# Attention scores from unsplit fp32 queries and keys, two heads side by side on TensorE

## The edit

Queries and keys are copied once, as fp32, from the bank in which they were transposed; ScalarE's rounded copies and VectorE's subtractions go, and VectorE makes the copies. A query bank holds two heads, the even one on rows 0 to 63 and the odd one on rows 64 to 127, and stays so; the keys of each head are stored on both halves. The scores of two units (same pair, same query tile) are issued together: one fp32 matmul of 64 rows each, on row groups 0 to 63 and 64 to 127, into two banks. They come in even units, ahead of the transposes, for units u + 2 and u + 3, where before each came three units ahead. The pair waits for the exponentials of unit u, whose bank it needs. The tensors keep their sizes; the second halves of the new ones are unused.

```diff
--- before.py
+++ after.py
@@ -97,11 +97,11 @@
 
         return (nc.sbuf_base + 31) // 32 * 32
 
-    q_stack, k_stack, at_stack = [], [], []
+    q_pair, k_stack, at_stack = [], [], []
     for i in range(2):
         at_stack.append(next_tensor())
-        q_stack.append(sb(f"q_stack{i}", [P, NQ, S], F32R))
-        k_stack.append(sb(f"k_stack{i}", [P, NKV, 2, S], F32R))
+        q_pair.append(sb(f"q_pair{i}", [P, 2, PAIRS, S]))
+        k_stack.append(sb(f"k_stack{i}", [P, NKV, 2, S]))
     at_wqkv = next_tensor()
     wqkv_hi = sb("wqkv_hi", [P, QKV], F32R)
     wqkv_lo = sb("wqkv_lo", [P, QKV], F32R)
@@ -255,7 +255,6 @@
     xt_hi_done = sem("xt_hi_done")
     roped = sem("roped")
     rope_sum = sem("rope_sum")
-    stacked_hi = sem("stacked_hi")
     stacked = sem("stacked")
 
     post_pe = sem("post_pe")
@@ -588,22 +587,6 @@
             act.wait_ge(prep_pe, c.nth(PREP_PE, 1))
             nc.scalar.activation(xt_hi[:], ps_prep[:], ACT.Copy).then_inc(xt_hi_done, 1)
 
-        def stack_hi(c, j, n):
-            tt, col = tile_and_columns(n)
-            cols = slice(tt * P, tt * P + P)
-            act.wait_ge(prep_pe, c.nth(PREP_PE, 1 + j + 1))
-            bank = prep_bank(c, ("turn", n))
-            for s in range(2):
-                rows = slice(s * HD, s * HD + HD)
-                if col < 2:
-                    src = bank[rows, :].rearrange("p (h t) -> p h t", h=4)
-                    last = nc.scalar.activation(q_stack[c.parity][0:HD, 8 * col + s:8 * col + 8:2, cols], src, ACT.Copy)
-                else:
-                    src = bank[rows, 0:2 * P].rearrange("p (h t) -> p h t", h=2)
-                    for d in range(2):
-                        last = nc.scalar.activation(k_stack[c.parity][d * HD:d * HD + HD, s:NKV:2, 0, cols], src, ACT.Copy)
-                last.then_inc(stacked_hi, 1)
-
         def exp(b, u):
             head, qt = unit(u)
             act.wait_ge(maxed, b.nth(UNITS, u + 1))
@@ -687,10 +670,6 @@
                     copy_y(b.plus(-1))
                 if left and u == PREP_X:
                     x_hi(b.plus(1))
-                if left and u in job_at:
-                    j, job = job_at[u]
-                    if job[0] == "turn":
-                        stack_hi(b.plus(1), j, job[1])
                 if not left and u == A_BIAS:
                     act.wait_ge(set_pe2, 1)
                     nc.scalar.activation(bias_cols[:], ps_prep[:, 0:CHUNKS + ES], ACT.Copy).then_inc(set_act2, 1)
@@ -740,12 +719,9 @@
                     dst = dst.rearrange("p (h e i) -> p h e i", e=2, i=HALF)
                 last = nc.scalar.activation(dst, src, ACT.Copy, scale=QK_SCALE if n < 2 else 1.0)
             last.then_inc(set_act, 1)
-        for n in range(PROJ):
-            if n == 1:
-                act.wait_ge(set_pe, 5)
-                nc.scalar.activation(wo_fold[:, 0, :], ps_out[:], ACT.Copy)
-                nc.scalar.activation(wo_fold[:, 1, :], ps_post[:], ACT.Copy).then_inc(set_act, 1)
-            stack_hi(Batch(0), job_of["turn", n], n)
+        act.wait_ge(set_pe, 5)
+        nc.scalar.activation(wo_fold[:, 0, :], ps_out[:], ACT.Copy)
+        nc.scalar.activation(wo_fold[:, 1, :], ps_post[:], ACT.Copy).then_inc(set_act, 1)
         exp(Batch(0), 0)
         exp(Batch(0), 1)
         slots(act, slot)
@@ -809,29 +785,26 @@
             nc.vector.tensor_tensor(rope_s[r][:, 0:width].rearrange("p (h i) -> p h i", i=HALF), src, sn,
                                     ALU.mult).then_inc(roped, 1)
 
-        def stack_lo(c, n):
+        def stack(c, j, n):
             tt, col = tile_and_columns(n)
             cols = slice(tt * P, tt * P + P)
             bank = prep_bank(c, ("turn", n))
-            for s in range(2):
-                dve.wait_ge(stacked_hi, c.nth(2 * PROJ, 2 * n + s + 1))
-                rows = slice(s * HD, s * HD + HD)
-                if col < 2:
-                    heads = q_stack[c.parity][:, 8 * col + s:8 * col + 8:2, cols]
-                    src = bank[rows, :].rearrange("p (h t) -> p h t", h=4)
-                    last = nc.vector.tensor_tensor(heads[HD:2 * HD], src, heads[0:HD].bitcast(F32), ALU.subtract)
-                else:
-                    src = bank[rows, 0:2 * P].rearrange("p (h t) -> p h t", h=2)
+            dve.wait_ge(prep_pe, c.nth(PREP_PE, 1 + j + 1))
+            if col < 2:
+                last = nc.vector.tensor_copy(q_pair[c.parity][:, 0, 4 * col:4 * col + 4, cols],
+                                             bank[:].rearrange("p (h t) -> p h t", h=4))
+            else:
+                for s in range(2):
+                    src = bank[s * HD:s * HD + HD, 0:2 * P].rearrange("p (h t) -> p h t", h=2)
                     for d in range(2):
-                        heads = k_stack[c.parity][d * HD:d * HD + HD, s:NKV:2, :, cols]
-                        last = nc.vector.tensor_tensor(heads[:, :, 1, :], src, heads[:, :, 0, :].bitcast(F32), ALU.subtract)
+                        last = nc.vector.tensor_copy(k_stack[c.parity][d * HD:d * HD + HD, s:NKV:2, 0, cols], src)
             last.then_inc(stacked, 1)
 
         def do_job(c, j, job):
             if job[0] == "proj":
                 rope_products(c, j, job[1])
             else:
-                stack_lo(c, job[1])
+                stack(c, j, job[1])
 
         def maxima(b, u):
             dve.wait_ge(scored, b.nth(UNITS, u + 1))
@@ -1012,10 +985,12 @@
 
         def slot(b, left=0, first=False):
             for u in range(UNITS):
-                if u + 3 < UNITS:
-                    maxima(b, u + 3)
-                elif left:
-                    maxima(b.plus(1), u + 3 - UNITS)
+                if u % 2 == 0:
+                    for v in (u + 2, u + 3):
+                        if v < UNITS:
+                            maxima(b, v)
+                        elif left:
+                            maxima(b.plus(1), v - UNITS)
                 if left and u == PREP_STATS:
                     norm_x(b.plus(1))
                 if left and u == PREP_NORM:
@@ -1076,13 +1051,13 @@
             if n < PROJ:
                 rope_products(c, job_of["proj", n], n)
             if n >= 2:
-                stack_lo(c, n - 2)
+                stack(c, job_of["turn", n - 2], n - 2)
         dve.wait_ge(set_act, 5)
         nc.vector.tensor_copy(wo_hi[:].rearrange("p (a c) d -> p a (c d)", a=2), wo_fold).then_inc(set_dve, 1)
         dve.wait_ge(set_dve, 8)
         nc.vector.tensor_tensor(wo_lo[:].rearrange("p (a c) d -> p a (c d)", a=2), wo_fold,
                                 wo_hi[:].rearrange("p (a c) d -> p a (c d)", a=2).bitcast(F32), ALU.subtract).then_inc(set_dve, 1)
-        for u in range(3):
+        for u in range(2):
             maxima(c, u)
         slots(dve, slot)
         a = Batch(NB - 1)
@@ -1148,21 +1123,23 @@
                 last.then_inc(prep_pe, 1)
 
         def scores(b, u, left=1):
-            head, qt = unit(u)
+
+            pair, qt = unit(u)[0] // 2, unit(u)[1]
             if u == 0:
                 pe.wait_ge(stacked, b.nth(PROJ, PROJ))
-            before = before_in_bank(u) + 1
-            if u == UNITS - 1:
+            if u == UNITS - 2:
                 if left:
                     pe.wait_ge(stacked, b.nth(PROJ, 2 * PROJ))
                 else:
                     pe.wait_ge(route_dve, ROUTE)
-            elif b.has(UNITS, before):
-                pe.wait_ge(exped, b.nth(UNITS, before))
-            out = bank_of(u)
-            q = q_stack[b.parity][:, head, qt * P:(qt + 1) * P]
-            mm(out[:], q, k_stack[b.parity][:, head // 4, 0, :], start=True, stop=False)
-            mm(out[:], q, k_stack[b.parity][:, head // 4, 1, :], start=False, stop=True).then_inc(scored, 1)
+                pe.wait_ge(exped, b.nth(UNITS, before_in_bank(u) + 1))
+            elif b.has(UNITS, before_in_bank(u + 1) + 1):
+                pe.wait_ge(exped, b.nth(UNITS, before_in_bank(u + 1) + 1))
+            q, k = q_pair[b.parity], k_stack[b.parity]
+            for odd in range(2):
+                rows = slice(odd * HD, odd * HD + HD)
+                mm(bank_of(u + odd)[:], q[rows, 0, pair, qt * P:(qt + 1) * P], k[rows, pair // 2, 0, :],
+                   start=True, stop=True).then_inc(scored, 1)
 
         def turn_probs(b, u):
             pe.wait_ge(exped, b.nth(UNITS, u + 1))
@@ -1277,11 +1254,12 @@
 
         def slot(b, left=0, first=False):
             for u in range(UNITS):
+                if u % 2 == 0:
+                    if u + 2 < UNITS:
+                        scores(b, u + 2, left)
+                    elif left:
+                        scores(b.plus(1), 0)
                 turn_probs(b, u)
-                if u + 3 < UNITS:
-                    scores(b, u + 3, left)
-                elif left:
-                    scores(b.plus(1), u + 3 - UNITS)
                 if u >= 4 or not first:
                     for k in ATTEND_AT.get(u % 4, ()):
```

(3 more changed lines are left out.)

## What the kernel has to compute

```python
def layer(x, ...):                      # x: (16, 512, 128) fp32
    x = x + _layernorm(attention(_layernorm(x)))
    x = x + _layernorm(experts(_layernorm(x)))
    return x

def attention(x, ...):                  # NQ, NKV, HD, RANK = 16, 4, 64, 8
    q = _lora_proj(x, Wq, qA, qB)       # x @ W.T + x @ A.T @ Bm.T * 2, then (b, 16, s, 64)
    k = _lora_proj(x, Wk, kA, kB)       # (b, 4, s, 64)
    v = _lora_proj(x, Wv, vA, vB)
    q, k = _rope(q, cos_h, sin_h), _rope(k, cos_h, sin_h)
    k, v = jnp.repeat(k, 4, axis=1), jnp.repeat(v, 4, axis=1)
    attn = softmax(einsum('bhqd,bhkd->bhqk', q, k) / sqrt(64))
    out = einsum('bhqk,bhkd->bhqd', attn, v)
    return _lora_proj(out.transpose(0, 2, 1, 3).reshape(b, s, 1024), Wo, oA, oB)

def experts(x, ...):                    # 64 experts of width 32, top 8 of the router's softmax,
    ...                                 # silu; two shared experts of width 256
```

## The kernel as it stood

| what | value |
|---|---|
| time, median of 3 runs | 2676.8 us (2671.06 to 2679.74) |
| span of the profiled execution | 2685.1 us (no separate time of it was given) |
| TensorE matmul busy (PE) | 2538.3 us, 95% |
| TensorE weight load (PEld) | 1774.5 us, 66% |
| VectorE (DVE) | 1961.7 us, 73% |
| ScalarE (ACT) | 2069.4 us, 77% |
| GpSimd (POOL) | 911.2 us, 34% |
| mean granted TensorE clock | 0.981 of full speed |

### One profiled run, no edit

One profiled execution on the slowest core, in us unless ns is written; L12 is line 12 of the kernel. 1 busy time (PEld: TensorE's weight loads), 2 busy tenths in 40 slices (PEclk: granted clock), 3 DMA queues, 4 the chain that ended last, 5 costly groups with the idle time before them and its releaser, 6 DMA issues.

```text
span 2685.1 us, 50444 instructions
## 1 busy us (share of the span) xinstructions
PE 2538.3 (95%) x14782; PEld 1774.5 (66%) x14782; DVE 1961.7 (73%) x3810; ACT 2069.4 (77%) x4491; POOL 911.2 (34%) x969
## 2 busy tenths in 40 slices
PE   7899999999999999999999999999998888888887
PEld 5666666666666666666666666666656667666666
DVE  4778777777878777777878777777766667676765
ACT  2797888979788887979788887979756666666666
POOL 1113132221313122121313222131236666666666
PEclk9899999999999999999999999999989999999999
DMA  1000000000000000000000000001000000000000
GB/s 37 5 1 13 9 5 9 5 10 5 9 10 9 9 5 10 5 9 6 13 9 5 10 5 9 9 1 44 17 9 13 17 19 23 12 23 16 20 20 20
DMA packets 58841, 32.81 MB, mean 12 GB/s; under 512 B 3830, under 2 KB 57892, under 8 KB 58588
## 3 DMA queue, kind: packets, MB, share of 16 engines
q1 hardware_dynamic: 56796, 28.38, 3.8%
q10 hardware_dynamic: 1792, 1.36, 0.2%
HBM read 21.34 MB, written 8.39 MB: 11 GB/s over the span
## 4 chain that ended last, share of the span: by engine, by line
PE 71%; issue 11%; DVE 7%; ACT 5%; POOL 3%; DVEq 2%; POOLq 0%; ACTq 0%; DMA 0%; SPq 0%
PE ps_turned L1172 17%; PE ps_out L1183 16%; PE ps_scores L1165 7%; PE ps_scores L1164 7%; POOL gated_lo L528 2%; DVE neg_max L840 2%; PE ps_prep L1147 2%; PE ps_post L1204 2%; PE ps_post L1210 2%; ACT probs L612 2%; PE ps_prep L1142 1%; PE ps_prep L1141 1%; PE ps_prep L1143 1%; PE ps_post L1211 1%; PE ps_post L1212 1%
## 5 line engine op out<-in xcount | busy, mean ns | idle before, releaser
L840 DVE TENSOR_REDUCE neg_max<-ps_scores 128x1 f32<-128x512 f32 x1008 | 689.2, 688 | 319.4 <-PE ps_scores L1165 309.1
L612 ACT ACTIVATE probs<-ps_scores,neg_max 128x512 f32<-128x512 f32 x1008 | 696.3, 691 | 183.6 <-DVE neg_max L840 161.6
L622 ACT ACTIVATE probs_t<-ps_turned 128x512 f32<-128x512 f32 x1024 | 611.7, 597 | 66.2 <-PE ps_turned L1172 64.5
L1172 PE MATMUL ps_turned<-ident,probs 128*128 128x128 f32 x4096 | 644.0, 280 | 11.8 <-issue 6.4
L1172 PEld LDWEIGHTS ps_turned<-ident,probs 128*128 128x128 f32 x4096 | 464.8, 141 | 237.8 <-issue 149.3
L1183 PE MATMUL ps_out<-probs_t,v_sb 128*64 128x256 f32 x4096 | 556.3, 392 | 0.2
L528 POOL TENSOR_TENSOR gated_lo<-gated,gated_hi 128x512 fp32r<-128x512 f32 x320 | 419.5, 1321 | 216.9 <-ACT gated_hi L663 200.9
L1164 PE MATMUL ps_scores<-k_stack,q_stack 128*128 128x512 f32 x1008 | 480.8, 477 | 2.1 <-DVE q_stack L822 2.1
L1183 PEld LDWEIGHTS ps_out<-probs_t,v_sb 128*64 128x64 f32 x4096 | 249.0, 136 | 259.8 <-issue 157.9
L514 POOL TENSOR_TENSOR rope_c<-rope_c,rope_s 128x256 f32<-128x256 f32 (+1 forms) x192 | 127.7, 665 | 828.0 <-DVE rope_s L809 828.0
L1165 PE MATMUL ps_scores<-k_stack,q_stack 128*128 128x512 f32 x1008 | 398.3, 395 | 0.0
(11 more groups left out here) (185 smaller groups left out, 3989.5 us busy)
## 6 DMA issues: line engine op xcount, KB each, us to landing
x_in<-in_L_attn_x_dram SPq DMA_DIRECT2D x16, 256.0 KB, 3.1
x_again<-in_L_attn_x_dram SPq DMA_DIRECT2D x16, 256.0 KB, 3.2
x_after_attention<-x SPq DMA_DIRECT2D x16, 256.0 KB, 2.3
x_in<-x_after_attention SPq DMA_DIRECT2D x16, 256.0 KB, 2.9
xe_again<-x_after_attention SPq DMA_DIRECT2D x16, 256.0 KB, 3.1
out_dram<-out_sb SPq DMA_DIRECT2D x16, 256.0 KB, 2.3
probs_t<-in_L_attn_Wq_dram ACTq DMA_DIRECT2D x1, 512.0 KB
probs_t<-in_L_attn_Wo_dram ACTq DMA_DIRECT2D x1, 512.0 KB, 8.0
```

What stands on the lines that cost most here:

```text
L612: nc.scalar.activation(probs[:, u % 4, :], bank_of(u)[:], ACT.Exp, bias=neg_max[:, u % 4:u % 4 + 1], accum_out=sums[b.parity][:, qt, head: ...
L622: nc.scalar.activation(probs_t[g % 2][:, u % 2, :, qo:qo + P], ps_turned[u % 2][:].rearrange("p (k q) -> p k q", k=4), ACT.Copy).then_inc( ...
L840: nc.vector.reduce_max(neg_max[:, u % 4:u % 4 + 1], bank_of(u)[:], AX_X, negate=True).then_inc(maxed, 1)
L1172: last = turn(ps_turned[u % 2][:, k * P:(k + 1) * P], probs[:, u % 4, k * P:(k + 1) * P], ident[:])
```

## On the chip

Run time went up by 3.5%.

The changed kernel took 2771.9 us (median of 4; 2766.2 to 2779.0) against 2678.3 us before (2671.1 to 2685.6): ratio 1.0349, 95% interval 1.0321 to 1.0376, so 3.5% slower. It stands inside the predicted 2690 to 2840 us, 29 us above the predicted 2743. The profiled execution took 2766.2 us, with a span of 2764.4 us.

The account below looks back on a forecast made before the run. The prediction took TensorE to bound the attention stage: +46 us for score pairs, +10 for transposes and +10 for stalls made +66 us, 2743 us. Its range was 2690 to 2840 us, with slower at 0.80.

Parts of the forecast that it names:

- TensorE bounds the stage: Attention stage: TensorE is the bound, busy 1640 of 1650 us at full clock, with ScalarE at 1396 and VectorE at 1262.
- An fp32 matmul of 512 columns costs two instructions of 0.43 to 0.44 us, and two heads run side by side: Attention scores: one 512-column fp32 instruction takes 0.44 us, a head's two 0.88, and two heads on row groups 0.88 a pair.
- The pair takes 1.03 us, 0.09 more than before: Attention scores: 0.88 us plus 0.15 of entry into another array shape, against 0.94 before; +46 us over 512 pairs.
- The transposes newly pay 0.15 us in a few pairs, +10 us: Transposes behind the scores: four pairs a batch, following the output projection, newly pay 0.15 us; +10 us.
- Shorter lead, +10 us of stalls: Attention units without preparation jobs: scores two units ahead instead of three bring some 10 us of TensorE stalls.
- What ScalarE and VectorE lose gives nothing: Query and key copies (142 us of query copies on ScalarE) and VectorE's subtractions lie off the path; removing them saves nothing.
- The faster kernel that the forecast set against its own (2646 us): Attention scores: entry hidden under weight loads, pair 0.88 us, 0.06 us saved 512 times, 2646 us; faster was given 0.13.

## Afterwards

### Why the prediction held, and where its terms were off

The main cause of the loss of 94 us is the form of the matmuls: 64-row fp32 work pays for one more change of the array's shape than 128-row work. With the changed order and the cheap copies (queries and keys copied once by VectorE, not split), but each head's scores as two 128-row fp32r matmuls of the shape and cost of before, the kernel took 2707.8 us; with one 64-row fp32 matmul a head it took 2771.9 us. That is 64 us. The order costs the rest and more: with cheap copies and the old matmuls, pairs two units ahead took 2707.8 us and single heads three units ahead 2666.6 us, 41 us. The cheap copies give 14 us back in the old order (2680.6 to 2666.6). 64 + 41 - 14 = 91. The shares hold for this way of taking the change apart: while queries and keys are still split, the order alone cost 84 us.

The time forecast, 2743 us, was 66 us more than before: +46 for the pairs, +10 for the transposes, +10 for stalls. By the traces these terms measured 54, 12 and about 30, and the set-up, which the forecast had at nothing, gave back 8: 88 us, where the medians lie 94 us apart. So the stalls came to 20 us more than forecast, and it was luck that the unforeseen 8 us of the set-up went the other way.

Step by step:

- **TensorE bounds the stage: right.** It is busy 118.86 of 119.10 us of a batch before and 122.87 of 124.20 after.
- **An fp32 matmul of 512 columns costs two instructions of 0.43 to 0.44 us, and two heads run side by side: right.** The pair takes 0.86 us behind the 48-row matmul, the one that spreads the inverse row sums. With both heads put on one row group it took 1.72 us there, and the kernel 3199 us.
- **The pair takes 1.03 us, 0.09 more than before: nearly right.** Predicted were 0.88 us and an entry of 0.15; measured were 0.86 and an entry of 0.20, so 1.06 us, in 28 of 32 pairs of a batch, and 0.86 in the four behind the 48-row matmul. Against 0.93 us before that is 3.4 us a batch, 54 us in 16 batches, where 46 were predicted.
- **The transposes newly pay 0.15 us in a few pairs, +10 us: right in size.** In every pair they are now behind 64-row work and take 0.59 us (32 times a batch, and 4 more behind the 48-row matmul). Before, 31 of the 64 did, behind the product with the values or the 48-row matmul. Five more at 0.15 us are 0.75 us a batch, 12 us.
- **Shorter lead, +10 us of stalls: this term was mis-sized, by a factor of three.** The prediction had put the stalls into the units without preparation work; they came in two other places. The first is the first 48-row matmul of each batch: its input passes through ScalarE behind an exponential whose scores were issued only in that same unit, and TensorE waits 1.3 us. With those small steps moved ahead of the exponential the wait disappeared from the trace and a batch shrank by 1.2 us. Less a wait of 0.4 us that went, this is about 1 us a batch. The second is the turn of the loop, 4.9 us where it was 1.7 before; over five turns that is 16 us. TensorE's idle time at the five turns is 8 us of it (14.5 us in all against 6.4). The rest goes with a lower clock, which the prediction did not have: after four of the five turns the granted clock fell to half for 3.4 to 6.8 us, and before the change after none. Together the two places are about 30 us.
- **What ScalarE and VectorE lose gives nothing: wrong.** It gives something in two places. The set-up, where TensorE waits for the copies, shrank by 8 us in the profiled execution, and by 9 us with the cheap copies alone; a part of that may be the granted clock, which differs there from execution to execution. And once the order is changed the split's copies do lie on the path: with the order alone changed, and the split kept, the kernel took 2766.1 us, as TensorE waited for VectorE's subtractions before the next projection (10.5 us in 29 waits between 400 and 1600 us, as the matmuls' modelled ends have it). Cheap copies take that back, 58 us (2766.1 to 2707.8), and shorten a batch by 3.3 us: in one batch, from one matmul's end to the next, 1.9 us at the projections, 0.9 at transposes and 0.5 at the output projection. So without the work that the change took off those two engines the shorter lead would have cost far more than the 10 us set aside for it.

Why the form loses, though its streaming is shorter (0.86 against 0.93 us): behind a pair of 64-row scores the array must change its shape once more. In the new order with 128-row scores the sequence is 0.20 us of entry from the product with the values, 0.93 us, transposes at 0.44 us: 1.57 us. With 64-row scores it is 0.20 + 0.86 us, and the transposes, which must come back to 128 rows, take 0.59: 1.65 us. That is 0.08 us more in 23 of a batch's 32 pairs. In five more, of which four come behind the output projection, 128-row scores pay for no change at all, and the 64-row form costs 0.28 us more; in the four behind the 48-row matmul it costs 0.11 us less. That makes 2.8 us a batch, 45 us in 16 batches. The rest of the 64 us is more waiting, 0.5 us a batch around the first 48-row matmul (8 us), and 2.3 us more at each of the five turns (12 us), where the lower clock comes in: 3.4 us of it in all with the 128-row form, 20.5 us with the 64-row one.

Why the new order costs 41 us even with 128-row scores and cheap copies: in 27 pairs of a batch the scores now pay 0.20 us where 27 groups of transposes paid 0.15, 1.3 us; 1 us of waiting at the first 48-row matmul comes on top, which makes up the 2.2 us by which a batch grew (118.67 to 120.88), and each turn took 0.9 us longer.

The page TensorEngine Tiling (Array Packing) of the Trainium skill (Tiling Modes, Key Properties) says that changing the tiling mode, not just the tile, drains TensorE. The costs in this trace agree: scores behind the 48-row matmul enter at no cost (0.86 us), and behind anything on 128 rows at 0.20 us. That the 48-row matmul runs in the same mode as 64-row scores is inferred from this cost, and the drain itself is not seen.

The faster kernel that the forecast set against its own (2646 us) did not come: it needed the entry hidden under the weight loads. Behind 128-row work it is not hidden in any of the traces, nor does it shrink with the work: with one-pass fp32r matmuls of 64 rows the pair still took 0.43 us, 0.20 more than its stream of 0.23.

### What to carry to other kernels

Count the changes of array shape between neighbouring matmuls before moving small ones onto row groups: two 64-row heads side by side halve the streaming, but here entry and exit cost 0.20 and 0.15 us a time, and an fp32r split on 128 rows already had nearly the same streaming without the exit. Put 64-row work next to other 64-row work, as behind the 48-row matmul here, where the entry cost nothing. Issuing more 64-row work per entry should help too, but was not tried. When a change shortens the lead of one stage over the next, look for small steps queued behind it and for the turns of the loop. And an engine that was off the path under the old order (the split's copies: 14 us) may be on it under the new one (58 us).

### What the runs showed of the hardware

In these traces entry to and exit from a shape cost the same whatever the work: 0.20 us into 64-row scores behind 128-row work, with two passes (1.06 instead of 0.86 us), with one (0.43 instead of 0.23) and with both heads on one row group (1.91 instead of 1.72); 0.20 us also into 128-row fp32r scores behind the product with the values, which has 64 columns (0.43 instead of 0.23 for the first matmul); 0.15 us into transposes behind 64-row work or the product with the values (0.59 instead of 0.44). Shape means here the rows and columns of the array that an instruction uses.

The loop's turn cost more than its idle time. Busy time by stretch, the changed kernel around one turn (stretch, length, PE, PEld, DVE, ACT, POOL, granted clock, DMA share, GB/s), and the same place in the kernel before:

```profile
564.00:566.00 2.00, 1.90 (x6) 0.68 (x7) 0.20 (x1) 0.00 (x0) 0.00 (x0) 0.66 0.05 16
566.00:568.00 2.00, 2.00 (x10) 1.49 (x10) 2.00 (x7) 1.40 (x4) 0.00 (x0) 0.50 0.00 0
```

```profile
551.00:553.00 2.00, 1.11 (x8) 0.98 (x9) 0.00 (x0) 0.54 (x1) 0.00 (x0) 1.00 0.05 12
553.00:555.00 2.00, 2.00 (x15) 1.09 (x12) 1.87 (x5) 1.79 (x6) 0.00 (x0) 1.00 0.02 4
```

TensorE had stood idle for 2.33 us ahead of the stretch in the changed kernel (1.21 us before). After it the granted clock was 0.50, the lower of its two levels (1.2 GHz), and eight transposes took 1.97 us instead of about 1.1; before the change the clock stayed at 1.00 through the turn. The other turns between 400 and 1600 us, each from TensorE's first matmul behind it:

```profile
817.70:830.00 12.30, 10.98 (x49) 5.39 (x49) 5.43 (x15) 5.76 (x14) 1.22 (x2) 0.74 0.01 3
1071.40:1082.00 10.60, 9.04 (x54) 4.66 (x54) 6.33 (x17) 5.86 (x15) 1.22 (x2) 1.00 0.02 4
1323.60:1336.00 12.40, 11.10 (x52) 5.65 (x53) 5.77 (x16) 5.76 (x14) 1.22 (x2) 0.77 0.01 3
1578.20:1590.00 11.80, 10.50 (x54) 5.48 (x54) 6.19 (x17) 5.76 (x14) 1.22 (x2) 0.86 0.02 3
```

The clock fell after idle times of 2.3, 3.4, 3.3 and 3.3 us and stayed at 1.00 after one of 2.1 us; in the kernel before it stayed at 1.00 after all five, of 1.2 to 1.5 us. The idle time alone does not decide: with 128-row scores in the new order and cheap copies the clock stayed at 1.00 after 2.3 us and fell after 2.0 us. What of the longer idle time is the loop's own and what comes of the emptied pipeline stays open.
